# Attention with the values product in two halves of 256 queries, and a later transpose of the maxima

**Trace summary.** One profiled execution on the slowest core, in us unless ns is written; L12 is line 12 of the kernel. 1 busy time (PEld: TensorE's weight loads), 2 busy tenths in 40 slices (PEclk: granted clock), 3 DMA queues, 4 the chain that ended last, 5 costly groups with the idle time before them and its releaser, 6 DMA issues.

```text
span 1179.7 us, 19442 instructions
## 1 busy us (share of the span) xinstructions
PE 1101.7 (93%) x6337; PEld 446.2 (38%) x6337; DVE 909.8 (77%) x1413; ACT 814.9 (69%) x1512; POOL 347.7 (29%) x852
## 2 busy tenths in 40 slices
PE   5979999999999999999999999999999988899990
PEld 2412222222222222222222235444444453799990
DVE  3589999999999999999999964433334878856665
ACT  2668888888888888888888874433333665345554
POOL 0366654225322253222322212000000000647662
PEclk9779999999999999999999999999999989999995
DMA  3313322032200222100201025110000000557764
GB/s 114 137 31 79 79 78 64 29 88 56 57 29 30 71 64 56 40 29 30 69 30 40 29 73 222 50 36 18 18 18 18 10 28 8 176 191 234 239 190 123
DMA packets 65495, 87.87 MB, mean 74 GB/s; under 512 B 28578, under 2 KB 39818, under 8 KB 64882
## 3 DMA queue, kind: packets, MB, share of 16 engines
q1 hardware_dynamic: 52434, 70.94, 18.9%
q0 software_dynamic: 10208, 13.45, 4.9%
q10 hardware_dynamic: 2758, 2.28, 0.6%
HBM read 60.83 MB, written 25.76 MB: 73 GB/s over the span
## 4 chain that ended last, share of the span: by engine, by line
PE 39%; issue 34%; POOL 19%; DVE 4%; DMA 2%; ACT 2%; POOLq 0%; SPq 0%; ACTq 0%; DVEq 0%
PE PS L1767 9%; PE PS L1757 9%; PE PS L1960 7%; POOL neg_m L643 6%; POOL big L456 4%; PE PS L1970 3%; POOL big L474 2%; PE PS L1532 1%; DVE mx L1079 1%; POOL m_cols L648 1%; POOL m_rest L649 1%; POOL m_cols L650 1%; POOL m_rest L651 1%; POOL m_cols L652 1%; PE PS L1916 1%
## 5 line engine op out<-in xcount | busy, mean ns | idle before, releaser
L1079 DVE TENSOR_REDUCE mx<-PS 128x1 f32<-128x1024 f32 x512 | 593.9, 1212 | 20.7 <-PE PS L1604 10.2
L1619 PE MATMUL PS<-big 59*128 59x512 bf16 x1024 | 294.9, 387 | 7.5 <-ACT xnT L814 1.8
L1604 PE MATMUL PS<-big 56*128 56x512 bf16 x1024 | 201.6, 385 | 16.3 <-DVE mx L1079 8.5
L814 ACT ACTIVATE xn<-PS 128x512 f32<-128x512 f32 x340 | 185.7, 604 | 27.0 <-PE PS L1619 27.0
L814 ACT ACTIVATE ctx_sb<-PS 128x512 f32<-128x512 f32 x344 | 187.8, 604 | 23.0 <-PE PS L1619 23.0
L814 ACT ACTIVATE xnT<-PS 128x512 f32<-128x512 f32 x340 | 185.6, 605 | 21.6 <-PE PS L1619 21.6
L1619 PEld LDWEIGHTS PS<-big 59*128 59x128 bf16 x1024 | 72.7, 93 | 322.1 <-ACT ctx_sb L814 97.1
L643 POOL TENSOR_SCALAR neg_m<-mx 128x1 f32<-128x1 f32 x256 | 68.9, 287 | 370.7 <-DVE mx L1079 370.7
L1209 DVE TENSOR_TENSOR ctx_sb<-big,PS 128x512 f32<-128x512 f32 x128 | 87.8, 687 | 116.3 <-PE PS L1767 70.4
L866 ACT ACTIVATE big<-PS,col_sb 128x512 f32<-128x512 f32 x128 | 87.8, 687 | 123.1 <-PE PS L1757 113.1
L702 POOL DMA_INDIRECT late<-xn_dram,gate_p x47 | 54.9, 1167 | 311.3 <-DVE gate_p L1410 274.3
(11 more groups left out here) (250 smaller groups left out, 1011.9 us busy)
## 6 DMA issues: line engine op xcount, KB each, us to landing
big<-in_w_in SPq DMA_DIRECT2D x47, 512.0 KB, 3.7
o_dram<-o_sum SPq DMA_DIRECT2D x64, 256.0 KB, 2.3
big<-parts_dram POOLq DMA_DIRECT2D x42, 128.0 KB, 4.6
w_bufs<-in_w SPq DMA_DIRECT2D x16, 256.0 KB, 2.6
big<-in_w_out SPq DMA_DIRECT2D x2, 2048.0 KB, 12.2
w_bufs<-o_dram SPq DMA_DIRECT2D x3, 1024.0 KB, 5.3
big<-parts_dram SPq DMA_DIRECT2D x62, 48.0 KB
big<-m_dram SPq DMA_DIRECT2D x128, 3.0 KB
```

What stands on the lines that cost most here:

```text
L814: nc.scalar.activation(probs[i % SLOTS][:, r, :], PS[:, SB + n % SLOTS, :], ACT.Exp, scale=DH ** -0.5).then_inc(exp_done, 1)
L1079: v.tensor_reduce(mx[:, b % 2, 2 * u + half:2 * u + half + 1], PS[:, MB + 2 * half:MB + 2 * half + 2, :].rearrange("p b n -> p (b n)"), AX ...
L1604: mm = pe.matmul(PS[:, MB + 2 * half + k, :], q_all[rows_of, h, t * P:(t + 1) * P], k_all[rows_of, h, half * CH:(half + 1) * CH], start=Tr ...
L1619: pe.matmul(PS[:, SB + n % SLOTS, :], k_all[rows_of, h, at:at + P], q_all[rows_of, h, qc * CH:(qc + 1) * CH], start=True, stop=True).then_ ...
```

**Starting point.**

| what | value |
|---|---|
| time, median of three runs | 1180.73 us |
| span of the profiled execution | 1179.7 us |
| TensorE busy in the span | 93% |
| VectorE busy in the span | 77% |
| ScalarE busy in the span | 69% |
| VectorE busy between 200 and 300 us, in the attention | 96.61 us |
| ScalarE busy between 200 and 300 us | 89.80 us |
| one reduction of the maxima (128x1024), mean | 1212 ns |
| one exponential (128x512), mean | 604 ns |
| one output copy (128x512) on ScalarE | 0.59 us |
| granted TensorE clock in the attention, 100 to 710 us | 1.00 |

**Computes.**

```python
qkv = x @ wqkv.T + bqkv
...
scores = jnp.einsum('bhqd,bhkd->bhqk', q, k) / jnp.sqrt(jnp.float32(dh))
attn = jax.nn.softmax(scores, axis=-1)
ctx = jnp.einsum('bhqk,bhkd->bhqd', attn, v)
```

**Modification.** The values product of a step is cut into two halves of 256 queries. A step becomes twice the same sequence: two scores, the maxima products of one half, and half of the values product of two steps earlier. VectorE's transpose of a block's maxima moves from behind the first step of the next block to before the second reduction of that block's second step. ScalarE's output copy moves behind all four exponentials of its step.

```diff
             for i in range(STEPS):
                 exps(i, 0)
+                exps(i, 1)
                 if i % TC == 1 and i > TC:
                     copy_output(i // TC - 1)
-                exps(i, 1)
...
                 for half in range(2):
+                    if (u, half) == (1, 1) and b > 0:
+                        turn(b - 1)
                     dve.wait_ge(mx_ready, 2 * g + half + 1)
...
                 maxima(g)
                 b = g // TC
-                if g % TC == 0 and b > 0:
-                    turn(b - 1)
...
-            def weigh_values(i):
+            def weigh_values(i, half):
...
-                pe.wait_ge(exp_done, TC * (i + 1))
-                if s == 0 and b > 0:
-                    pe.wait_ge(o_copied, b)
+                at = slice(half * CH // 2, (half + 1) * CH // 2)
+                if half == 0:
+                    pe.wait_ge(exp_done, TC * (i + 1))
+                    if s == 0 and b > 0:
+                        pe.wait_ge(o_copied, b)
                 for r in range(TC):
-                    at = (key_tile(s, r) * H + h) * VROW
-                    mm = pe.matmul(PS[VW * r:VW * (r + 1), PVB, :], v_cols[:, at:at + VW], probs[i % SLOTS][:, r, :],
-                                   start=(s == 0), stop=(s == TC - 1))
-                mm.then_inc(pv_done, 1)
+                    v_at = (key_tile(s, r) * H + h) * VROW
+                    mm = pe.matmul(PS[VW * r:VW * (r + 1), PVB, at], v_cols[:, v_at:v_at + VW],
+                                   probs[i % SLOTS][:, r, at], start=(s == 0 and half == 0),
+                                   stop=(s == TC - 1 and half == 1))
+                if half == 1:
+                    mm.then_inc(pv_done, 1)
...
             for i in range(STEPS):
-                if i + LEAD < STEPS:
-                    maxima_half(i + LEAD, 0)
-                scores(i, 0)
-                if i + LEAD < STEPS:
-                    maxima_half(i + LEAD, 1)
-                scores(i, 1)
-                if i >= 2:
-                    weigh_values(i - 2)
-                scores(i, 2)
-                scores(i, 3)
+                for half in range(2):
+                    scores(i, 2 * half)
+                    scores(i, 2 * half + 1)
+                    if i + LEAD < STEPS:
+                        maxima_half(i + LEAD, half)
+                    if i >= 2:
+                        weigh_values(i - 2, half)
```

More of the change, by code:

```diff
@@ L1721, in _ @@
                     turn_rows(0)
-            weigh_values(STEPS - 2)
+            weigh_values(STEPS - 2, 0)
+            weigh_values(STEPS - 2, 1)
             turn_rows(1)
             turn_rows(2)
-            weigh_values(STEPS - 1)
+            weigh_values(STEPS - 1, 0)
+            weigh_values(STEPS - 1, 1)
             for c in range(LATE):
```

**Forecast.** VectorE was taken as the attention's bound, floor 9.1 us per block. Half steps (8.8 us per block) plus 0.4 us copy wait gave 9.2 to 9.45; at 9.35, 25 us gained over some 62 blocks: 1156 us, range 1142 to 1174.

**Outcome.** The edit cost 1.8% of the run time.

The changed kernel takes 1205.53 us (median of four runs, 1196.46 to 1207.37) against 1181.41 us before (median of four runs, the three of the table before and one more): a ratio of 1.0182, with an interval of 1.0141 to 1.0222. It is slower, where the prediction had it at 1156 us. The profiled execution has a span of 1205.4 us.

The account below looks back on a forecast made before the run.

Parts of the forecast that it names:

- both waits should go: Attention blocks: VectorE's 0.16 us before the transpose and its wait for TensorE's next maxima both vanish, opening its 9.1 us floor.
- The half step: Attention, TensorE: two scores, the maxima and half a values product were estimated at 1.1 us, 8.8 us per block.
- the wait for the output copy: Attention: the copy (0.59 us) directly precedes the next values half, priced at 0.4 us of TensorE's wait per block.
- the block was put at 9.35 us: Attention: a block was put at 9.2 to 9.45 us; at 9.35 it gains 0.4 us in some 62 blocks.
- the terms as written: Half step on TensorE: 0.22 us two scores, 0.3 maxima and switch to values, 0.55 to 0.6 half a values product.
- staggered scores: Attention: each pair's second score waits for an exponential; half step 1.25 us, block 10.0, 1196 us; chance for slower 0.07.
- The 0.16 us that VectorE waits ahead of the transpose: Attention: VectorE's wait per block until GpSimd has split the maxima, 0.16 us, was expected to go.

**Why the prediction was wrong.**

The main cause of the slowdown is the later transpose of the maxima. Put alone into the kernel before, it took the time to 1204.1 us (ratio 1.018), as much as the whole change (1205.53 us, 1.0182, where 1156 us was predicted); with the transpose alone put back in the changed kernel the time was 1184.0 us (1.0024).

**The step that failed.** VectorE waits twice in a block of the kernel before: 0.16 us ahead of the transpose, until GpSimd has the maxima split, and for TensorE's next maxima. The prediction said that with halved values products and the transpose one reduction later "both waits should go", and booked the move as a gain alone. It never followed what the transpose feeds: a write of the maxima to DRAM, a read back into the rows beside the queries, and then the scores of that block, which run two blocks behind its maxima. What the move changed is the place of that write against the prefetch of the next chunk's queries, which GpSimd issues when it has split the maxima: 0.34 us behind it before, 1.07 us after. With that the write took 4.43 us instead of 1.43, and the trip from transpose to scores 7.5 us, or 10.3 behind a gather of 1 MB of outputs (429.82 to 440.09). The time left for the trip had shrunk too, from 7.0 us to 5.3:

```profile
403.10 0.21 DVE L1088 STREAM_TRANSPOSE m_turned<-m_cols 128x32 bf16<-128x32 bf16 x1
...
410.09 0.38 PE L1619 MATMUL PS<-big 59*128 59x512 bf16 x1
```

```profile
408.76 0.20 DVE L1090 STREAM_TRANSPOSE m_turned<-m_cols 128x32 bf16<-128x32 bf16 x1
...
414.04 0.39 PE L1619 MATMUL PS<-big 59*128 59x512 bf16 x2
```

The first pair is before, the second after: a transpose, and the first score that needs its rows. This lead is not what the move of the transpose costs: it was 5.7 us with the transpose put back (1184.0 us) and 6.0 us with the late transpose alone (1204.1 us). TensorE's waits for the rows rose from 1.5 to 32.4 us. After a wait of 4.92 us the granted clock was 0.53 between 440 and 445 us, and a half step took 1.98 us instead of 1.11.

**Shown from three sides.** Beside the two runs with the transpose alone moved and put back, two more separate the trip from the rest. With the prefetch issued only when the rows had landed, the late transpose was harmless in the blocks with a prefetch of the second and third chunk: the write took 1.43 us, and these chunks went from 165.8 and 168.9 us to 157.8 and 156.6. The first chunk got no better (172.9 us), and the kernel took 1186.38 us. With the maxima made ten steps ahead of the scores instead of eight, the write stayed slow (4.56 us) but nobody waited for it in those blocks, and the kernel took 1173.27 us, 0.7% less than before. The same ten steps in the kernel before gave no gain (1182.76 us).

The write and the prefetch are issued by different engines, and still the one holds up the other. The page "DMA: Bandwidth & Descriptors" of the Trainium skill, section "Issuing engines are not separate DMA queues", says that transfers run on the same 16 DMA engines and interleave, whichever engine started them; the trace agrees that they share, with 1.43 against 4.43 us for the same 8 KB. But the write comes behind the prefetch rather than between its parts. In the three kernels with a late transpose and an unmoved prefetch, 27 writes of the second and third chunk, in blocks without a gather, were issued 1.06 to 3.6 us after the prefetch, and all ended 5.4 to 6.5 us after it. The prefetch's second transfer lands some 5.2 us after the first is issued (an estimate: 0.6 us for one issue, and a median of 4.6 us from issue to landing).

**What was right.** The half step was put at 1.1 us and took 1.11 to 1.13; the wait for the output copy was put at 0.4 us a block and was 0.39 us at 410.12, 27.1 us in 61 waits; the block was put at 9.35 us and takes 9.40 wherever nothing is late. There is some luck in the last: the terms as written (0.22, 0.3 and 0.55 to 0.6 us for a half step, eight of them, and 0.4) add up to 9.0 to 9.4 us, not to the 9.2 to 9.45 that was stated. The last chunk, which has no prefetch, went from 146.5 to 140.5 us for 15 blocks, some 0.7 us of it only because the very last transpose is not moved. Two scores of a pair do overlap (0.39 us for both), so the way to a slower kernel that the prediction named, staggered scores, did not occur. The kernel became slower for another reason.

**What was half right.** The 0.16 us that VectorE waits ahead of the transpose was counted as time to be won. With the late transpose alone undisturbed blocks stayed at 9.76 us: TensorE's order set the pace, and VectorE's wait only moved to the next maxima (0.23 us). Only with the values in halves does the wait before the transpose count: blocks take 9.56 us with the early transpose and 9.40 with the late one. And the halves without the late transpose brought no time either (1184.0 us): 13.2 us of waits for rows, the longest behind a gather, spent what the shorter blocks won.

**What stays open.** Why a gather that caused no wait in the kernel before (write 1.44 us, issued 4.0 us after it) holds the write up for 5.7 us with the transpose put back (issued 3.8 us after it) was not isolated. In all seven traces the five writes issued 4.0 to 4.3 us after a gather took 1.4 to 1.7 us and the fifteen issued 1.1 to 3.9 us after one took 2.5 to 8.8, but one at 4.6 us took 6.7, so the distance alone does not settle it. Open is also what holds up the first chunk when only the prefetch is moved: TensorE waits there for the output copy (15.4 us), which waits for a store, while loads of queries still stand ahead of the write. The later output copy and the new order of scores and maxima were not run alone. And 3.6 us of the difference between the two profiled executions lie behind the attention, which the change leaves alone: 300 to 350 us behind the last values product the granted clock was 0.93 after and 1.00 before. It was 0.93 there in the three other profiled executions with the late transpose, too, and 1.00 in the two without; why is not known.

**What to carry to other kernels.**

When an operation is moved later, follow its result through every DMA to the engine that finally waits, and compare the trip's longest time, not its median, with what is left; here the write alone had a median of 1.4 us and a longest of 6.8. Look also at what other queues issue in the moment that the move opens: 0.73 us decided whether a small write mostly went ahead of 256 KB (0.34 us behind their issue) or behind them (1.07 us). And idle time on a busy engine is a gain only if that engine sets the pace.

**What the runs showed of the hardware.**

In the kernel before, a write of 8 KB from the sync queue took 1.42 to 1.43 us, from its issue to that of the read behind it, in all eleven blocks of the second and third chunk where it was issued 0.33 or 0.34 us after GpSimd's two transfers of 128 KB had begun to be issued. It took 4.0 to 5.1 us when it came 1.06 to 1.46 us after, in the changed kernel, in the kernel before with the late transpose alone, and in the changed kernel with ten steps. But 0.34 us is no safe distance: in the kernel before with ten steps two writes 0.33 and 0.34 us after took 4.4 and 2.8 us, one 0.39 us after took 4.7 us in the changed kernel with the transpose put back, and one 0.14 us after took 3.4 us in the changed kernel with ten steps. Blocks that also carry a gather or the spreading of the inverses are left out of these figures; they show up to 8.8 us.

The section "Latency and other measured facts" of the page "DMA: Bandwidth & Descriptors" of the Trainium skill gives about 1 us to the first byte for a transfer issued by GpSimd and about 0.6 us for one from the sync queue. By these figures a write 0.34 us later would still be first and one 1.07 us later would not (an estimate from that page: 0.94 and 1.67 us against 1). The slow writes 0.14, 0.33 and 0.34 us after do not fit it, and no run here shows the first bytes themselves.
